# Wider products in the first retention of a two-layer block, its weights' chain first, and state sums as a scan

**Trace summary.** One profiled execution on the slowest core, in us unless ns is written; L12 is line 12 of the kernel. 1 busy time (PEld: TensorE's weight loads), 2 busy tenths in 40 slices (PEclk: granted clock), 3 DMA queues, 4 the chain that ended last, 5 costly groups with the idle time before them and its releaser, 6 DMA issues.

```text
span 125.8 us, 4209 instructions; the slowest of 8 cores (122.3 to 125.8 us)
## 1 busy us (share of the span) xinstructions
PE 108.6 (86%) x1668; PEld 88.7 (71%) x1668; DVE 81.7 (65%) x260; ACT 75.2 (60%) x254; POOL 47.9 (38%) x97
## 2 busy tenths in 40 slices
PE   5696899986957379499999999999999999999990
PEld 1233678754845277288898888888689889898880
DVE  0157979957077738998359886258974837966641
ACT  4016598996622066389757895365597365589620
POOL 4706587259920005444507005029305518050000
PEclk9999999999599968999999999999999999999999
DMA  5799993000000000000000000000000000000013
GB/s 65 189 339 298 315 311 139 3 5 5 8 5 0 5 0 5 0 0 0 0 5 3 3 0 5 5 0 0 0 5 5 5 0 0 0 5 0 3 42 125
DMA packets 2211, 5.99 MB, mean 48 GB/s; under 512 B 384, under 2 KB 1040, under 8 KB 2192
## 3 DMA queue, kind: packets, MB, share of 16 engines
q1 hardware_dynamic: 2016, 5.70, 15.2%
q10 hardware_dynamic: 176, 0.02, 0.2%
HBM read 5.20 MB, written 0.52 MB: 46 GB/s over the span
## 4 chain that ended last, share of the span: by engine, by line
PE 61%; DVE 13%; DMA 8%; issue 7%; POOL 6%; ACT 2%; SPq 1%; DVEq 0%; POOLq 0%; ACTq 0%
PE ps L553 11%; PE ps L571 10%; PE ps L282 9%; DMA first<-in_first 8%; PE ps L269 5%; PE ps L326 4%; PE ps L365 3%; PE ps L344 3%; POOL grstd L779 3%; PE ps L510 2%; PE ps L451 2%; PE ps L334 2%; DVE work L946 2%; DVE work L1009 2%; PE ps L497 2%
## 5 line engine op out<-in xcount | busy, mean ns | idle before, releaser
L754 ACT ACTIVATE work<-ps,columns 128x256 f32<-128x256 f32 x32 | 14.7, 474 | 8.3 <-PE ps L553 8.0
L553 PE MATMUL ps<-xn,big 128*128 128x256 f32 x64 | 18.9, 392 | 0.0
L282 PE MATMUL ps<-wb,xt 128*128 128x256 f32 x48 | 11.5, 381 | 0.3 <-ACT vv L700 0.3
L553 PEld LDWEIGHTS ps<-xn,big 128*128 128x128 f32 x64 | 10.3, 190 | 1.0 <-issue 0.4
L946 DVE TENSOR_TENSOR work<-ps,small 128x1024 f32<-128x1024 f32 (+1 forms) x8 | 7.3, 953 | 5.3 <-PE ps L326 5.3
L779 POOL TENSOR_TENSOR grstd<-gve,mhalf 128x8 f32<-128x8 f32 x4 | 6.5, 1639 | 9.5 <-DVE gve L1059 9.5
L282 PEld LDWEIGHTS ps<-wb,xt 128*128 128x128 f32 x48 | 8.7, 190 | 1.7 <-ACT vv L700 0.7
L571 PE MATMUL ps<-w_c,work 128*128 128x129 f32 x64 | 8.8, 274 | 0.0
L571 PEld LDWEIGHTS ps<-w_c,work 128*128 128x128 f32 x64 | 8.3, 191 | 0.4
L571 PE MATMUL ps<-big,work 128*128 128x128 f32 x64 | 8.6, 275 | 0.0
L571 PEld LDWEIGHTS ps<-big,work 128*128 128x128 f32 x64 | 8.2, 192 | 0.5
(11 more groups left out here) (215 smaller groups left out, 290.0 us busy)
## 6 DMA issues: line engine op xcount, KB each, us to landing
both<-in_x SPq DMA_DIRECT2D x2, 512.0 KB, 7.0
rot<-in_rotb SPq DMA_DIRECT2D x2, 512.0 KB, 14.0
first<-in_first SPq DMA_DIRECT2D x1, 768.0 KB, 9.5
big<-in_big SPq DMA_DIRECT2D x1, 768.0 KB, 12.6
rot<-in_rota SPq DMA_DIRECT2D x1, 512.0 KB, 10.8
wb<-in_wb SPq DMA_DIRECT2D x1, 512.0 KB, 12.4
out_x<-both SPq DMA_DIRECT2D x4, 128.0 KB, 1.8
small<-in_small SPq DMA_DIRECT2D x1, 320.0 KB, 11.6
```

The costliest lines, as they stand in the source:

```text
L282: mm = nc.tensor.matmul(bank(b, k, j * width, width), src[:, j], w, start=True, stop=True, skip_group_check=True)
L553: nc.tensor.matmul(bank(b, 3 - half % 2, 0, T2), w1_s[:, f, :], xn[b][:, pair(h)].rearrange("p j n -> p (j n)"), start=True, stop=True, sk ...
L754: nc.scalar.activation(hid[b][:, h, f, :], bank(b, 3 - half % 2, 0, T2), ACT.Gelu_apprx_tanh, bias=b1_s[:, f:f + 1]).then_inc(s["act", b], 1)
```

**Old kernel.**

| | before |
|---|---|
| median of 3 runs | 127.67 us (126.77 to 128.28) |
| profiled execution, its own time | 127.55 us |
| span of its slowest core (core 5), first to last instruction | 125.8 us |
| spans of all cores | 122.3 to 125.8 us |
| mean granted TensorE clock, as a share of full speed | 0.959 to 0.973 |
| busy on core 5: PE, DVE, ACT, POOL | 108.6, 81.7, 75.2, 47.9 us |
| PE busy in 0-24, 24-48, 48-60, 60-100 us | 19.6, 17.2, 10.1, 39.5 us |
| granted clock in 28-32, 32-36, 44-48 us | 0.89, 0.68, 0.60 |
| PE's share of the chain that ended last | 61% |

**Reference program.**

```
x = x + 0.5 * ffn(layernorm(x))                    # weights quantised to int4, plus a rank-16 term
Q, K = rotate(x @ W_Q), rotate(x @ W_K); V = x @ W_V          # 8 heads of 16 features, x normalised
scores = (Q @ K.T) * D          # D[n, m] = gamma_h ** (n - m) for n >= m, else 0
Y = scores @ V                  # then a norm per head, a gate silu(x @ W_G), and W_O
x = x + Y;  x = x + 0.5 * ffn(layernorm(x))
x = x + 0.5 * routed_ffn(layernorm(x))             # half of the tokens, chosen by a router's rank
x = x + retention_2(layernorm(x))                  # 4 heads, keys of 32, values of 64, chunks of 64
x = x + 0.5 * routed_ffn(layernorm(x))
```

**Patch.**

- The weights' chain on VectorE is no longer interleaved with the moments of lane 0, which follow it. On GpSimd the bias is added to the input first, and ScalarE then centres the sum in place; before, ScalarE centred and GpSimd added the bias behind the inverse root. The order on VectorE begins varA2 x10A0 x11A0 valueA2 x10A1 (before: valueA2 varA2 x10A0 x11A0 x10A1). The warm-up products of TensorE go from 12 to 7.
- In block A the values are no longer padded. A state product is 64 by 64 for two groups at once (16 in place of 32 for a lane), and `kept` removes what does not belong. A carry product takes 64 rows and 128 query columns (both masked copies of the queries, 14 products in place of 28); an attend product takes 128 columns (32 in place of 64). The output then has both heads' variants in two column halves; ScalarE (y0, y1) and VectorE (sel0, sel1) select by `hm`, where one ScalarE copy stood.
- In both blocks the running sums are one scan instruction on VectorE, (sum + state) * kept, over 512 columns with the chunks innermost, in place of four additions on GpSimd. The zero in `kept` at each last chunk restarts the sum.
- Carry and attend are split in two halves of heads, each of which waits for its own half of the masked scores. The orders of all engines are new throughout.

```diff
-WARM = (4, 2, 4, 2)
+WARM = (6, 1)
...
         qm = lanes("qm", [P, 2, 2, T2])
-        va = lanes("va", [P, NT, H0, 2 * E0])
         vv = lanes("vv", [P, NT, VF])
-        um = lanes("um", [P, NH, V1])
+        um = lanes("um", [P, V1, NH])
+        kept = [sb(f"kept{k}", [P, V1, NH]) for k in range(2)]
...
             def states_a(b):
                 for c in range(NT):
                     for e in range(2):
-                        for g in range(G):
-                            rows = slice(32 * g, 32 * g + 32)
-                            v = va[b][keys_of(e), c, 2 * g:2 * g + 2, :]
-                            v = bass.AP(v.tensor, v.offset, [v.ap[0], [48, 2], [1, E0]])
-                            mm = nc.tensor.matmul(bank(b, 2 + e, c * 2 * E0, 2 * E0)[rows].rearrange("p (e n) -> p e n", e=2),
-                                                  kqr[b][keys_of(e), c // 2, c % 2, 0, rows], v, start=True, stop=True,
-                                                  skip_group_check=True)
+                        for g in range(2):
+                            rows = slice(64 * g, 64 * g + 64)
+                            mm = nc.tensor.matmul(bank(b, 2 + e, BANK // 2 + c * HC, HC)[rows],
+                                                  kqr[b][keys_of(e), c // 2, c % 2, 0, rows], vv[b][keys_of(e), c, rows],
+                                                  start=True, stop=True, skip_group_check=True)
                 mm.then_inc(s["state", b], 1)
...
+            def queries_of(b, rows, i):
+                c, e = i // 2, i % 2
+                first = (c % 2) * P + e * HC
+                return qm[b][rows, c // 2, :, first:first + HC]
...
+            def y_of(b, rows, c, e):
+                return bank(b, e)[rows].rearrange("p (h c n) -> p h c n", h=2, c=NT)[:, :, c]
+
+            def carry_a(b, half):
+                rows = slice(64 * half, 64 * half + 64)
                 for i in range(1, NH):
-                    for g in range(G):
-                        rows = slice(32 * g, 32 * g + 32)
-                        mm = nc.tensor.matmul(bank(b, i % 2, i // 2 * HC, HC)[rows], um[b][rows, i - 1, 0:2 * E0],
-                                              kt_at(b, rows, i, 1), start=(i <= 2), stop=False, skip_group_check=True)
-                mm.then_inc(s["carry", b], 1)
-
-            def attend_a(b):
+                    nc.tensor.matmul(y_of(b, rows, i // 2, i % 2), um[b][rows, :, i - 1], queries_of(b, rows, i),
+                                     start=(i <= 2), stop=False, skip_group_check=True)
+
+            def attend_a(b, half):
                 for c in range(NT):
-                    for eh in range(2):
-                        for e in range(2):
-                            for g in range(G):
-                                at = ((g * NT + c) * 2 + eh) * HC
-                                mm = nc.tensor.matmul(bank(b, e, c * HC, HC)[32 * g:32 * g + 32],
-                                                      va[b][keys_of(e), c, 2 * g + eh, :], sc[b][keys_of(e), at:at + HC],
-                                                      start=False, stop=(eh == 1), skip_group_check=True)
+                    for e in range(2):
+                        for g in (2 * half, 2 * half + 1):
+                            rows = slice(32 * g, 32 * g + 32)
+                            at = (g * NT + c) * P
+                            mm = nc.tensor.matmul(y_of(b, rows, c, e), vv[b][keys_of(e), c, rows],
+                                                  sc[b][keys_of(e), at:at + P].rearrange("p (h n) -> p h n", h=2),
+                                                  start=False, stop=True, skip_group_check=True)
                 mm.then_inc(s["y", b], 1)
...
-            def carry_b(b):
+            def carry_b(b, half):
                 for i in range(1, NH):
-                    for hd in range(H1):
+                    for hd in (2 * half, 2 * half + 1):
                         rows = slice(K1 * hd, K1 * (hd + 1))
-                        mm = nc.tensor.matmul(y_at(b, hd, i // 2, i % 2), kt_at(b, rows, i, 1), um[b][rows, i - 1, :],
-                                              start=(i <= 2), stop=False, skip_group_check=True)
-                mm.then_inc(s["carry", b], 1)
-
-            def attend_b(b):
+                        nc.tensor.matmul(y_at(b, hd, i // 2, i % 2), kt_at(b, rows, i, 1), um[b][rows, :, i - 1],
+                                         start=(i <= 2), stop=False, skip_group_check=True)
...
-            warm_up(WARM[1])
             less_part(0)
-            warm_up(WARM[2])
             pe.wait_ge(s["w_raw"], 1)
             nc.tensor.matmul(bank(1, 3, 0, DW), cen[:, 0:P], w_raw[:], start=True, stop=True).then_inc(s["lead_mm"], 1)
             less_part(1)
-            warm_up(WARM[3])
...
-                    wait(pe, "msk", b, 2 * n - 1)
-                    hold(step, blk, b, 0, BANK // 2)
-                    wait(pe, "msk", b, 2 * n)
+                    if blk == A:
+                        scores_a(b)
+                    else:
+                        scores_b(b)
+                elif step in ("carry0", "carry1"):
+                    wait(pe, "msk", b, u)
                     wait(pe, "um_sum", b, n)
...
+                elif step in ("attend0", "attend1"):
+                    wait(pe, "msk", b, u)
...
             def centred(b):
                 wait(act, "var_in", b, 1)
-                for j in range(NT):
-                    ins = nc.scalar.activation(xb[b][:, j, 0:P], xin[b][:, j, :], ACT.Identity, bias=mv[b][:, 4, j:j + 1])
-                ins.then_inc(s["xc", b], 1)
+                for half in range(2):
+                    wait(act, "xc", b, half + 1)
+                    for j in (2 * half, 2 * half + 1):
+                        ins = nc.scalar.activation(xb[b][:, j, 0:P], xb[b][:, j, 0:P], ACT.Identity, bias=mv[b][:, 4, j:j + 1])
+                    ins.then_inc(s["xb", b], 1)
...
-            centred(0)
             for part in (1, 2):
                 act.wait_ge(s["less"], part)
                 part_of_bias(part)
+            centred(0)
...
+                    state = banks(b, 2, 2).rearrange("p (e h c x) -> p h e c x", e=2, h=2, c=NT)[:, 1]
+                    nc.scalar.copy(um[b][:].rearrange("p x (c e) -> p e c x", e=2), state).then_inc(s["um", b], 1)
...
+                elif step in ("y0", "y1"):
+                    wait(act, "y", b, 2)
+                    to = yt[b][:].rearrange("p (c e n) -> p e c n", c=NT, e=2)[:, half]
+                    nc.scalar.activation(to, bank(b, half, 0, T2).rearrange("p (c n) -> p c n", c=NT), ACT.Copy, scale=hm[:, 0:1]) \
+                        .then_inc(s["ysel", b], 1)
...
-            def sum_states(b, width, n):
-
-                odd, even, after = (um[b][:, k:k + 5:2, 0:width] for k in (1, 0, 2))
-                wait(pool, "um", b, n)
-                ordered(nc.gpsimd.tensor_tensor(odd, odd, even, ALU.add))
-                ordered(nc.gpsimd.tensor_tensor(um[b][:, 3, 0:width], um[b][:, 3, 0:width], um[b][:, 1, 0:width], ALU.add))
-                ordered(nc.gpsimd.tensor_tensor(um[b][:, 5, 0:width], um[b][:, 5, 0:width], um[b][:, 3, 0:width], ALU.add))
-                nc.gpsimd.tensor_tensor(after, after, odd, ALU.add).then_inc(s["um_sum", b], 1)
-
             def first_norm(b):
+                wait(pool, "x_in", b, 16)
+                pool.wait_ge(s["w_bias"], 1)
+                for half in range(2):
+                    nc.gpsimd.tensor_tensor(xb[b][:, pair(half), 0:P], xin[b][:, pair(half)], tiles_of(bias_b[:, 0:P], 2, P), ALU.add) \
+                        .then_inc(s["xc", b], 1)
                 wait(pool, "var_in", b, 2)
                 root(r_in[b][:], ve_in[b][:], NT).then_inc(s["r_in", b], 1)
-                wait(pool, "xc", b, 1)
-                wait(pool, "var_in", b, 3)
-                pool.wait_ge(s["w_bias"], 1)
-                for half in range(2):
-                    nc.gpsimd.tensor_tensor(xb[b][:, pair(half)], xb[b][:, pair(half)], tiles_of(bias_b[:], 2, DW), ALU.add) \
-                        .then_inc(s["xb", b], 1)
...
-                nc.vector.tensor_scalar(xb[b][:, :, P:DW], total.rearrange("p (j a) -> p j a", a=1), 0.5, None, ALU.mult) \
+                dve.wait_ge(s["w_bias"], 1)
+                nc.vector.tensor_scalar(xb[b][:, :, P:DW], total.rearrange("p (j a) -> p j a", a=1), 0.5, bias_b[:, P:DW], ALU.mult, ALU.add) \
                     .then_inc(s["var_in", b], 1)
...
+            nc.vector.memset(kept[B][:], 1.0)
+            ordered(nc.vector.memset(kept[A][:], 0.0))
+            ordered(nc.vector.memset(kept[B][:, :, NH - 1:NH], 0.0))
+            for g in range(G):
+                x = slice(2 * E0 * (g % 2), 2 * E0 * (g % 2 + 1))
+                nc.vector.memset(kept[A][2 * E0 * g:2 * E0 * (g + 1), x, 0:NH - 1], 1.0)
             dve.wait_ge(s["lead_in"], 16)
```

(148 more changed lines are left out.)

10 lines of the change are left out of this document (3 added, 7 removed), and 74 rows, old and new, of the table ORDER.

**Predicted.** First 48 us: no single limit, TensorE, VectorE and waits in turn; behind, TensorE nearly full. Start -2.2, attends -2.3, carries +0.6, state products -0.4, scan and selection +0.8: -3.5 us, 127.7 to 124.2 us, range 120.5 to 127.6.

**Effect.** New time over old: 1.0415, so slower.

| | before | changed |
|---|---|---|
| median of the runs | 127.84 us | 132.66 us (132.59 to 133.41, 4 runs) |
| ratio | | 1.0415, 95% interval 1.036 to 1.0471: slower |
| span of the slowest core in the profile | 125.8 us (core 5) | 130.9 us (core 6) |
| spans, median of the 8 cores | 124.6 us | 129.1 us |
| busy PE, DVE, ACT, POOL | 108.6, 81.7, 75.2, 47.9 us | 115.3, 91.5, 75.6, 41.3 us |

A forecast was written before the change was run, and what follows sets the result against it.

The forecast's parts named there:

- The start: Start of the kernel: moments first and bias add beside the chain, 2.6 us, of which 2.2 us counted as saved.
- The carries of block A: First retention: 28 records for 56 in 1.62 us, taking 0.9 us, or 3.5 us without overlap; counted as +0.6 us.
- strongest counter-case: Block A's carries run one tile at a time, +1.9 us a lane; part of the case for about 132 us.
- The attends and the stall: First retention: wide attend priced as the scores, 2.01 us for up to 3.96; saves 1.9 and 0.4 us by lane.
- Scan and selection: VectorE: scan of 0.6 to 1.2 us ahead of the masks; with head selection in two steps, +0.8 us.
- What is won early reaches the end: Gains in the first 48 us should reach the end, as TensorE is nearly full behind them.
- way to the other side: Carries one tile at a time, scans delaying every mask, start gaining only 1.33 us: +4.6, about 132 us; slower 0.09.

**Why the prediction was wrong.**

The kernel was forecast 3.5 us faster (124.2 us, with a range to 127.6); it is 4.8 us slower. **The main cause is two steps of the change that cost 6.7 us together, in a change that otherwise gains 1.1% (1.4 to 1.8 us).** One is that the carries of the two halves of heads no longer alternate on TensorE: taking them in turn again brought 132.66 to 129.13 us. The other is that the 8 KB of column vectors are issued second by ScalarE, behind the rank-16 factors and just as SyncE issues 1 MB of rows: putting their transfer first again, on top of that, brought 129.13 to 125.94 us, 1.1% under the kernel before (ratio 0.9855 to 0.9927). Below, x1 is the sum after a block's first feed-forward and x2 the sum after its retention; their starts, and the ends of spans, are medians over the cores.

- *The start, forecast -2.2 us.* The moments of lane 1 ahead of the value weights and the bias sum beside the chain are together worth what was said: with the columns first, x1 starts at 11.4 us in place of 13.75, -2.35 us. What failed is that two swapped lines of the change were not priced. The columns, issued 0.44 us later, landed after 7.1 us instead of 3.3 us (5.1 to 7.1 for 2.5 to 3.4 us over the cores), and the bias products, the rank-16 product behind them, the end of the weights' chain and the bias sum all waited. In the kernel before the swap alone cost 1.9% (ratio 1.0185, interval 1.009 to 1.0279), about 2.4 us, and in the changed kernel it costs 3.2 us. Before, VectorE waits until 11.57 us for the first retention's weights ahead of x1 anyway, which may hide a part of the delay; the two prices do not lie far enough apart to show it.
- *The carries of block A, forecast +0.6 us.* This is the term that was mis-sized. The 31 ns a record were read from the scores, where products on different rows and columns of the array follow each other; that gave 0.9 us a lane, the case without overlap 3.5 us, and +0.6 us follows from neither. All products of one half sit on the same 64 rows and 64 columns; they measured 139 ns a record, 1.95 us for 14, 7.8 us in all for 2.9 before. The forecast named this as its strongest counter-case, with +1.9 us a lane, and gave slower a chance of only 0.09. Alternating the halves made 28 records as long as 14 had been (1.96 us). The Trainium skill's page "TensorEngine Tiling (Array Packing)", section Tiling Modes, says that different tiles can load weights and multiply in parallel; the trace agrees, and shows that the program's order decides whether there is a different tile to run.
- *Block B, forecast nothing.* The sum had no term for it, though the diff splits its carries and attends in halves too. With the same 112 records of the same shape its carries went from 1.7 to 4.6 us busy, its attends from 4.2 to 4.6 us. Here TensorE was nearly full: from x1 of block B to the end of the span the kernel took 64.3 us in place of 62.2. Heads in turn gave 2.3 us for the carries, contiguous states as well 1.7 us.
- *The stride, forecast nothing.* The scan leaves the states with the chunks innermost, so the carries read every eighth element. With adjacent columns, a kernel that multiplies other numbers and counts for its time alone, the halved carries took the kernel to 130.88 us in place of 132.66; block B's half went from 1.14 to 0.68 us, block A's from 1.95 to 1.74 us. With both causes undone the stride still costs 1 to 2 us. The Trainium skill's page "SBUF — State Buffer", section "Door 1: The DMA port swizzle", says that a float32 operand strides for free up to 4 elements and each new 16-byte line pays; at 8 elements the trace agrees that it pays, with 41 against 24 ns a record, and no run tried another step.
- *The attends and the stall, forecast -2.3 us.* Right or better in size: 1.56 us in one lane and 2.16 us in the other, in place of 2.4 and 3.96 us, and the 2.20 us in which TensorE waited for nothing that the profile shows are absent in the changed kernel. That they were a wait for instructions was argued and stays so; no run isolated it.
- *Scan and selection, forecast +0.8 us.* Too small, by what the traces show, though no run took them out. The scan was priced at 0.6 to 1.2 us and took 1.23 us in block B and 1.91 and 1.96 us in block A; ScalarE's copy of the states took 1.10 us where block B's took 0.59. The selection sits in VectorE's queue behind the other lane's norm: TensorE waited 1.51 us for it in the changed kernel and 3.08 us with the carries in turn, on all eight cores, where it waited 0.68 us for ScalarE's copy before. So of the 3.9 us of TensorE that carries in turn free in the first retention 1.6 us are waited away: from x1 to x2 it takes 33.1 us with the halves, 31.4 us with both causes undone and 32.5 us before.
- *What is won early reaches the end.* Only in part: with both causes undone the gain is 3.5 us at x2 of block A and 1.95 us at the end of the span. That 3.5 us is the very sum that was forecast is in part luck: the carries cost more than their term (3.9 us busy for 2.9, +1.0), the attends gave more, the wait for the selection was not in the sum, and TensorE's clock fell in both kernels in that stretch, to 0.75 to 0.92 from 32 to 44 us here. Block B and what follows give the rest back. With the carries in turn TensorE waits 1.33 us in block B for the second mask (0.2 us before), as VectorE does the sums x2 between the two masks, and the carries and attends are 0.8 us longer than before (6.7 for 5.9 us busy); these 1.9 us are enough for the 1.6 us given back, but no run removed the wait. The contiguous read, which took out the 0.6 us that the carries are longer and shortened block A's too, brought the end 1 to 2 us forward.

The forecast's way to the other side, 132 us, came near the measured time partly by other terms. Its carries were real. But its largest part was 4.8 us for scans that delay every mask, and in the changed kernel's trace the masks of the four retentions start 0.9, 0.04, 0.04 and 0.1 us after their scores end; block B's products and the columns took that place.

**What to carry to other kernels.**

Price small products on parts of the TensorE array by their neighbours: look which rows and columns the next product in program order uses, and split a group of products only so that each part still holds different ones. Read every swapped line of a diff against the chain at the start, DMA issues above all: here the smallest transfer landed last of the two when it was issued second, and the chain hung on it. Where a new data layout suits one instruction (a scan), time the readers of that layout, and put stages that already fill TensorE into the sum even if the change's name doesn't mention them. Before reading a stage by the start of one instruction, look whether that instruction has moved in its engine's order.

**What the runs showed that was not expected.**

8 KB of column vectors (128 rows of 64 bytes) landed 3.3 us after their issue when issued at 0.72 us, and 7.1 us after it when issued at 1.16 us, as SyncE issued the 1 MB of the two lanes. The 16 KB of rank-16 factors (16 rows) in that second place took 4.9 us, and 2.9 us in the first (on the slowest cores; over all cores of the two kernels 2.9 to 6.1 and 1.9 to 2.9 us). Whether the place behind the other small transfer or the 1 MB at the same moment makes the difference, no run separated.

The same scan over 512 columns took 1.9 us in block A and 1.2 us in block B. Timeline of the changed kernel, core 6:

```profile
29.16 1.72 POOL L848 TENSOR_TENSOR gb<-gate,small 128x512 f32<-128x512 f32 x1
...
30.00 1.96 DVE L1019 TENSOR_TENSOR_SCAN um<-um,kept 128x512 f32<-128x512 f32 x1 [0.25 <-ACT um L726]
...
34.02 1.26 POOL L848 TENSOR_TENSOR gb<-gate,small 128x512 f32<-128x512 f32 x1
...
34.46 1.91 DVE L1019 TENSOR_TENSOR_SCAN um<-um,kept 128x512 f32<-128x512 f32 x1
...
35.41 1.80 POOL L824 TENSOR_TENSOR w_c<-big,w_c 128x512 f32<-128x512 f32 x1
```

In block A GpSimd works in SBUF during both scans, and two of its three instructions beside them took longer too: 1.72 us for a product (`gb`) that took 1.27 us in the kernel before, 1.80 us for a subtraction (`w_c`) that took 1.04 us. The third, `gb` at 34.02 us, beside the second scan for 0.8 us, took 1.26 us as before. In block B GpSimd was idle, and both scans took 1.23 us. That the two slow each other is what these rows suggest; no run separated them.
